# Another order of every engine's instructions, written out flat, in a gated attention and spiking feed-forward block

**Profiler page.** The page is one execution under the profiler, slowest core; times in us unless marked ns, Lnnn a source line. Parts: engine busy times, 40 slices in busy tenths (PEclk is TensorE's granted clock), DMA queues, the critical chain, the costliest instruction groups (busy, mean ns, idle before and its releaser), DMA issues.

```text
span 1092.9 us, 24541 instructions
## 1 busy us (share of the span) xinstructions
PE 932.2 (85%) x7874; PEld 677.3 (62%) x7874; DVE 926.0 (85%) x1453; ACT 717.5 (66%) x1283; POOL 724.9 (66%) x486
## 2 busy tenths in 40 slices
PE   1467798898989899898989988989899998989986
PEld 0133576666766666666666666666666676667776
DVE  6688788889998899899989989999889999887623
ACT  2235676677667667766766776676677766667763
POOL 3444577766777776677777767677776777774343
PEclk9868899999999999999999999999999999999998
DMA  4667656656656655675566557656655765655220
GB/s 132 77 88 120 106 96 113 91 95 101 114 99 98 110 85 100 101 117 97 99 107 98 91 97 115 102 98 104 108 86 95 110 108 100 99 93 96 50 50 21
DMA packets 168476, 105.68 MB, mean 97 GB/s; under 512 B 25584, under 2 KB 159984, under 8 KB 168432
## 3 DMA queue, kind: packets, MB, share of 16 engines
q1 hardware_dynamic: 168432, 105.12, 57.9%
HBM read 36.11 MB, written 8.91 MB: 41 GB/s over the span
## 4 chain that ended last, share of the span: by engine, by line
DVE 27%; issue 26%; PE 20%; POOL 10%; SPq 3%; ACT 3%; DMA 2%; DVEq 1%; ACTq 0%; POOLq 0%
DVE turned L714 7%; DVE xn L647 6%; DVE mx L701 5%; POOL on L459 4%; PE u_bank L878 3%; DVE st L635 3%; POOL parts L315 3%; PE ga L819 3%; PE score L863 3%; PE max L851 2%; PE y_bank L916 2%; DMA stack<-parts 2%; DVE cnt L662 2%; PE ga L830 2%; POOL ca_lo L447 2%
## 5 line engine op out<-in xcount | busy, mean ns | idle before, releaser
L701 DVE TENSOR_REDUCE mx<-max 128x2 f32<-128x512 f32 x512 | 331.8, 677 | 95.7 <-PE max L851 94.0
L577 ACT ACTIVATE probs<-score 128x512 f32<-128x512 f32 x512 | 305.1, 605 | 85.4 <-PE score L863 81.0
L432 POOL TENSOR_TENSOR hid_lo<-hidden,hid_hi 128x512 fp32r<-128x512 f32 x128 | 196.3, 1534 | 140.5 <-ACT hid_hi L505 140.1
L851 PE MATMUL max<-stack 96*128 96x256 bf16 x1024 | 197.9, 287 | 81.4 <-DVE mx L701 70.3
L863 PE MATMUL score<-stack 99*128 99x256 bf16 x1024 | 202.2, 280 | 5.3 <-ACT probs L577 1.2
L851 PEld LDWEIGHTS max<-stack 96*128 96x128 bf16 x1024 | 67.4, 100 | 188.1 <-DVE mx L701 129.9
L916 PE MATMUL y_bank<-wproj_hi,hid_hi 128*128 128x256 f32 x512 | 157.3, 307 | 0.0
L916 PE MATMUL y_bank<-wproj_hi,hid_lo 128*128 128x256 f32 x512 | 143.7, 281 | 0.0
L916 PE MATMUL y_bank<-wproj_lo,hid_hi 128*128 128x256 f32 x512 | 143.3, 280 | 0.0
L714 DVE TENSOR_TENSOR turned<-qk,sin_sb 32x1024 f32<-32x1024 f32 x64 | 132.6, 2072 | 8.4 <-ACT qk L527 3.8
L878 PE MATMUL u_bank<-probs,vp 128*32 128x256 f32 x2048 | 138.6, 389 | 0.0
(11 more groups left out here) (92 smaller groups left out, 2160.3 us busy)
## 6 DMA issues: line engine op xcount, KB each, us to landing
stack<-parts SPq DMA_DIRECT2D x384, 128.0 KB, 4.7
xa<-in_x SPq DMA_DIRECT2D x32, 256.0 KB, 5.2
ca<-in_ctx SPq DMA_DIRECT2D x32, 256.0 KB, 4.7
xr<-in_x SPq DMA_DIRECT2D x32, 256.0 KB, 2.8
oc<-usb SPq DMA_DIRECT2D x128, 64.0 KB, 2.4
rec<-scratch SPq DMA_DIRECT2D x128, 64.0 KB, 2.2
out<-fo SPq DMA_DIRECT2D x32, 256.0 KB, 2.1
sums<-usb SPq DMA_DIRECT2D x128, 4.0 KB, 3.1
```

The costliest lines, as they stand in the source:

```text
L432: nc.gpsimd.tensor_tensor(hid_lo[:, f, :, :], hid[f % 2], hid_hi[:, f, :, :].bitcast(F32), ALU.subtract).then_inc(lo_done, 1)
L577: nc.scalar.activation(probs[:, n % 8, :, :], score_bank[n % 2][:, :].rearrange("p (n t) -> p n t", n=2), ACT.Exp, scale=1.0 / D ** 0.5).t ...
L701: nc.vector.tensor_reduce(mx[u.par][:, :, n // H, n % H], max_bank[n % 2][:, :].rearrange("p (n t) -> p n t", n=2), AX.X, ALU.max, negate= ...
L851: last = nc.tensor.matmul(max_bank[n % 2][:, half * T:(half + 1) * T], q[0:KROWS, half * 128:half * 128 + 128], k[0:KROWS, :], start=True, ...
```

**Timings so far.**

| what | before |
|---|---|
| median of 3 runs | 1094.43 us (1094.11 to 1096.25) |
| span of the profiled execution | 1092.9 us, 24541 instructions |
| TensorE matmul / weight load busy | 932.2 us (85%) / 677.3 us (62%) |
| VectorE busy | 926.0 us (85%) |
| ScalarE busy | 717.5 us (66%) |
| GpSimd busy | 724.9 us (66%) |
| DMA | 105.68 MB, mean 97 GB/s |
| chain that ended last | VectorE 27%, "issue" 26%, TensorE 20%, GpSimd 10% |

**Reference program.**

```python
def attention(x, c):                       # x: (64, 128, 256), already normalized
    q = einsum('oc,bct->bot', Wq, x) + bq[None, :, None]     # k, v from c alike
    q, k, v = rope(split_heads(q)), rope(split_heads(k)), split_heads(v)
    p = softmax(einsum('bhtc,bhsc->bhts', q, k) / sqrt(16))
    o = einsum('bhts,bhsc->bhtc', p, v)
    return einsum('oc,bct->bot', Wo, merge_heads(o)) + bo[None, :, None]

def ffn(x):
    y = einsum('bsf,df->bsd', square(relu(einsum('bsd,fd->bsf', x, W_fc))), W_proj)
    mem, spikes = 0, 0
    for _ in range(5):
        mem = 0.9 * mem + y - (mem > 1)
        spikes += mem > 1
    return spikes / 5

x = x + tanh(g_xattn) * attention(layernorm(x), ctx)
x = x + tanh(g_ffn) * ffn(layernorm(x))
```

**Change tried.** The hardware loop over the bodies 6 to 27 is replaced by the same bodies written out with constant unit numbers (waits that `wait_peeled` gives only to such bodies then stand in all of them), and `SCHEDULE` gets other slots for nearly every step. No operation is added or removed.

```diff
 SLOTS = 64
 SCHEDULE = {
-    "q": [0], "k": [2], "v": [7], "max": [2, 2, 6, 8, 12, 16, 18, 22, 26, 28, 32, 34, 39, 42, 46, 48],
-    "turn_max": [51], "score": [9, 14, 18, 22, 26, 28, 30, 34, 38, 40, 44, 46, 50, 54, 56, 61],
-    "v_product": [30, 44, 56, 67], "wo": [55], "turn": [16], "fc": [28, 34, 41, 46],
-    "proj": [46, 49, 66, 66, 70, 71, 76, 79],
-
-    "q_out": [3], "k_out": [4], "part1": [20], "part2": [28], "v_out": [4], "ctx_high": [26],
-    "xn_high": [42], "exp": [17, 19, 23, 25, 27, 27, 31, 34, 39, 40, 44, 46, 52, 54, 56, 58],
-    "u_out": [44, 71], "attn": [56], "xh": [24], "relu": [33, 36, 42, 46], "square": [36, 40, 46, 54],
-    "high": [39, 44, 52, 58], "y_out": [21],
-
-
-    "ctx_low": [40], "rs1": [25], "scaled": [13], "rope": [16], "rest1": [20], "part3": [31],
-    "gated": [47], "x2": [55], "rs2": [14], "low": [38, 47, 52, 56],
-
-    "stats1": [26], "norm1": [38], "xn_low": [49], "turned": [2, 2],
-    "take_max": [0, 2, 6, 8, 12, 16, 18, 22, 26, 28, 32, 38, 38, 46, 46, 48], "max_parts": [60],
-    "recip": [26], "stats2": [0], "norm2": [10], "xl": [22], "count": [24, 30, 30, 36, 42, 46],
-
-
-    "load_x": [0], "load_ctx": [2], "load_residual": [4], "stack": [47, 56], "stack_max": [52],
-    "move_sums": [2], "move_v": [11], "put_sums": [12], "spread_sums": [22], "store": [49],
+    "q": [6], "k": [5], "v": [17],
+    "max": [9, 12, 18, 24, 28, 33, 39, 48, 52, 54, 54, 57, 58, 61, 62, 65], "turn_max": [66],
+    "score": [12, 15, 18, 18, 26, 28, 37, 51, 52, 56, 63, 64, 67, 67, 70, 71],
+    "v_product": [41, 66, 72, 80], "wo": [67], "turn": [40], "fc": [52, 53, 56, 60],
+    "proj": [61, 68, 69, 75, 84, 85, 95, 104], "q_out": [3], "k_out": [1], "part1": [13],
+    "part2": [36], "v_out": [10], "ctx_high": [39], "xn_high": [60],
+    "exp": [8, 8, 10, 10, 11, 14, 25, 29, 34, 48, 55, 55, 59, 60, 67, 70], "u_out": [58, 73],
+    "attn": [63], "xh": [17], "relu": [41, 41, 45, 52], "square": [41, 44, 51, 64],
+    "high": [43, 48, 63, 69], "y_out": [28], "ctx_low": [46], "rs1": [24], "scaled": [9],
+    "rope": [24], "rest1": [24], "part3": [25], "gated": [60], "x2": [72], "rs2": [19],
+    "low": [39, 39, 71, 77], "stats1": [25], "norm1": [55], "xn_low": [56], "turned": [4, 6],
+    "take_max": [6, 7, 7, 8, 8, 14, 16, 27, 28, 34, 37, 46, 49, 52, 53, 54], "max_parts": [56],
+    "recip": [23], "stats2": [4], "norm2": [12], "xl": [19], "count": [26, 27, 31, 44, 46, 60],
+    "load_x": [5], "load_ctx": [10], "load_residual": [16], "stack": [60, 68], "stack_max": [61],
+    "move_sums": [12], "move_v": [22], "put_sums": [40], "spread_sums": [44], "store": [63],
 }
...
             for i in range(-LEAD, 2 * first):
                 body(at(0, i))
                 once(i)
-            with eng.Fori(first, last + 1) as r:
-                for k in range(2):
-                    body(at(r, k))
+            for i in range(2 * first, 2 * (last + 1)):
+                body(at(0, i))
             for i in range(2 * (last + 1), UNITS + LAG):
                 body(at(0, i))
```

**Estimate beforehand.** It took mutual waiting of TensorE and VectorE over two banks as the limit, with VectorE's 28.9 us a pair as floor; near half gone, 1.2 us over 28 pairs, 34 us, gave 1061 us, 8 in 10 within 1020 to 1106.

**Effect.** The kernel now needs 7.7% less time.

The kernel takes 1010.87 us (1010.5 to 1011.38, 4 runs) against 1094.27 us for the kernel before on the same chip: ratio 0.9235, 95% interval 0.9223 to 0.9246, so 83 us less. It executes 22,160 instructions instead of 24,541, and none of the 7874 matmuls, 1453 VectorE, 1283 ScalarE and 486 GpSimd instructions is gone: what went are register, move and branch instructions.

A forecast was written before the change was run, and what follows sets the result against it.

The forecast's parts named there:

- The side (faster): Whole kernel: TensorE and VectorE wait for each other over two banks, near half goes; faster by over 0.2%, chance 0.65.
- The busy times as fixed, with only waiting to win: Steady pairs: no operation goes away, so an order wins only mutual waiting, 1.2 us a pair, 34 us over 28 pairs.
- the floor: Steady pairs: VectorE's busy time, 28.9 us a pair, taken as the least period an order can reach.
- TensorE's busy time as fixed at 28.6 us: Steady pairs: TensorE busy 119.5 us in 132 us, 28.6 us a pair, with the clock already full.
- The flat form at nothing: Hardware loop written out: put at nothing, since waits, not branches, stand in the rows.
- Filling and draining at nothing: Start and end of the pipeline: left as they are, no gain counted.
- The way to the slower side: GpSimd's bunched work over VectorE's, late maxima starting scores late: adds 1 us a pair, about 1125 us; slower 0.28.

**Why the prediction was right about the side and wrong about the size.**

A pair is two of the 64 batches, and the period the time by which one pair follows the other in the steady stretch.

**The main cause.** The kernel is 83 us faster (1094.3 to 1010.9) because of the order alone; with the loop written out and the old order kept it took 1094.8 us. The new orders of TensorE, ScalarE and VectorE fit each other, so that TensorE finds its operands ready: in the window from 200 to 860 us it is busy 94% instead of 90%, it does 5593 matmuls instead of 5127, and its idle time a pair fell from 3.2 to 1.6 us. Each order is only good with the others: with VectorE's steps put back alone the kernel took 1222 us, with TensorE's and ScalarE's put back 1406 us, with GpSimd's 1013 us. The DMA queue's new slots were never put back alone, so their part is not known. About 52 of the 83 us are there even when GpSimd reads nothing and so cannot hold VectorE's two-input operations up (with its operations replaced by memsets of about their length the old order took 1013 us and the new one 961); the other 31 or so come from collisions with GpSimd that now cost less, a split taken from four kernels and not exact.

**The side (faster): right.** The prediction said that TensorE and VectorE idle for each other over the two banks of the maxima (81.4 and 95.7 us), and that near half of it would go. TensorE's part fell to 35.9 us, 56% less, VectorE's to 35.6, 63% less. That wait was rightly named, but it is not all that the order won.

**The busy times as fixed, with only waiting to win: wrong, and the step that failed.** The prediction took the engines' busy time a pair (VectorE 28.9 us, TensorE 28.6) as work that no order can shorten, called VectorE's the floor, and gave the order near half of the idle time on top: 1.2 us a pair, 34 us. Measured were 2.5 us a pair (31.5 to 29.0), 70 us over 28 pairs, twice the forecast. By the counts from 200 to 860 us (where the period goes from 31.7 to 29.0) TensorE's idle time gave 1.5 us a pair (3.15 to 1.63), near the forecast, and its busy time another 1.1. VectorE's busy time fell by 3.6 us, to 25.3, while its idle time in sum even grew, from 2.8 to 3.7 us. The period stopped at 29.0 us, beside the floor of 28.9, but that is chance: VectorE was busy only 25.3 us of it, and with GpSimd only writing the new order ran at 27.3. Busy time held waiting: the rotation fell from 2072 to 1488 ns with the same operands, the first normalization from 949 to 505 ns, the low half of the normalized input from 983 to 674 ns. With GpSimd writing only, VectorE needed 24.3 us in the old order and 22.2 in the new. The prediction had the sign of this in hand: it named the 2072 ns beside an undisturbed rotation of 1.22 us (the 1.59 us of "issue" before it lie inside the rotation ahead of it, which lasted 3.03 us), and used it only as a way to get slower, never as time that an order can win back.

The Trainium skill, page "Perfetto Trace Analysis", section "Identifying the Most-Contended Engine", takes occupancy as a fair measure of VectorE's distance to its limit. Here it was not: 28.9 us of occupancy a pair became 25.3 by the order alone and 22.2 with GpSimd only writing, with the same VectorE instructions, and the measurement decides. Of TensorE the same section says that matmul busy time is no good measure of this distance, and that the arithmetic done and the weight-load busy time are to be used instead; in these traces, where matmul busy time reads 99.5% of the window (new order, GpSimd writing only), weight loads read 79%.

**TensorE's busy time as fixed at 28.6 us: off by 1.1.** The rows give 28.5, and after the change the same products are busy 27.4 us a pair, and 27.2 where TensorE hardly stops. Most of it is in the score products: 6.2 us busy a pair before and 5.5 after, from 200 to 860 us (202.2 and 177.2 us in the whole kernel). In the kernel after some of them run four in a row, and four take 0.60 us where two take 0.39 (start, us):

```profile
564.03 0.60 PE L854 MATMUL score<-stack 99*128 99x256 bf16 x4
...
569.42 0.39 PE L854 MATMUL score<-stack 99*128 99x256 bf16 x2
```

**The flat form at nothing: right.** The ratio of the old order written out was 1.001 (0.9999 to 1.0021).

**Filling and draining at nothing: off by 13 us.** Of the 83 us, 8 lie before the first finished pair (170.8 to 162.9 us), where the granted clock of the first 100 us is 0.98 instead of 0.83 and TensorE is busy 51.2 instead of 45.3 us; how much of the 8 us the clock gave and how much the order was not separated. Some 5 to 7 us more lie in draining: the last six gaps between finished pairs take 118.6 instead of 125.8 us. The steady stretch alone would have given about 1024 us, within the 1020 to 1106 us that the prediction stated.

**The way to the slower side: did not come.** The prediction feared that GpSimd's bunched work over VectorE's and maxima that come late for the scores would add 1 us a pair, "about 1125 us" (over the 28 pairs that is 1122). GpSimd's "scaled" was indeed held up more (2465 to 3384 ns), but on an engine with 30% of its time free. Late maxima cost TensorE 3.1 us of idle time before the score matmuls in the whole kernel.

**What to carry to other kernels.**

A busy time that two engines can stretch for each other is no floor: compare each group's mean with its shortest undisturbed piece first, and count the difference as time that an order may win. What a stretched operation costs depends on where it stands: the rotation at 2.1 us led the old order's chain of waits (7% of the span), while under the new order, with GpSimd's steps put back and the rotation at 2.1 us again, the kernel lost only 2 us. And an order is a property of the whole program: judge the orders of engines that hand work back and forth through two buffers together. With VectorE's old order among the others' new ones this kernel was 12% slower than before, with TensorE's and ScalarE's 29%.

**What was not expected of the hardware.**

- The loop's registers, moves and branches, 2,385 instructions over 22 of the pipeline's 38 bodies, cost no measurable time (ratio without them 1.001, 0.9999 to 1.0021).
- A GpSimd that only writes frees VectorE's two-input operations (2098 to 1214 ns, 1154 to 682 ns) but not always the normalization by per-partition scalars: in the old order the first went from 910 to 1428 ns, the second from 1112 to 490.
- The loads of x took 617 ns to issue (median) with the old order written out and 409 in the loop. The chain of waits of the kernel after shows 10% in the DMA queue; with nothing read by GpSimd and the same slots, TensorE was busy 99.5% of the steady window, so the queue did not set the time there.
